# Reordering one turn of a pipelined audio layer: which TensorE steps stand next to which

**Profile.** One profiled execution on the slowest core, in us unless ns is written; L12 is line 12 of the kernel. 1 busy time (PEld: TensorE's weight loads), 2 busy tenths in 40 slices (PEclk: granted clock), 3 DMA queues, 4 the chain that ended last, 5 costly groups with the idle time before them and its releaser, 6 DMA issues.

```text
span 1379.1 us, 28946 instructions
## 1 busy us (share of the span) xinstructions
PE 1326.5 (96%) x11692; PEld 624.8 (45%) x11692; DVE 1081.9 (78%) x2428; ACT 875.9 (64%) x1192; POOL 415.9 (30%) x795
## 2 busy tenths in 40 slices
PE   5689999999999999999999999999999999999996
PEld 4334444444444444444444444444444444444432
DVE  5367888888888888888888888888888888888653
ACT  3346676766667676666667666666766666665653
POOL 3222323233323323332332333233233323321113
PEclk9789999999999999999999999999999999999998
DMA  3000000000000000000000000000000000000000
GB/s 88 9 9 10 9 2 13 14 13 14 14 9 6 13 14 13 14 13 7 8 14 13 13 14 14 4 11 14 14 13 14 14 2 13 14 9 6 6 9 8
DMA packets 40750, 17.67 MB, mean 13 GB/s; under 512 B 34726, under 2 KB 40102, under 8 KB 40552
## 3 DMA queue, kind: packets, MB, share of 16 engines
q1 hardware_dynamic: 39928, 14.74, 4.3%
q10 hardware_dynamic: 688, 1.07, 0.4%
HBM read 10.72 MB, written 4.06 MB: 11 GB/s over the span
## 4 chain that ended last, share of the span: by engine, by line
PE 92%; DVE 4%; ACT 2%; DMA 1%; issue 1%; POOL 0%; ACTq 0%; SPq 0%; POOLq 0%; DVEq 0%
PE psum L858 16%; PE psum L918 16%; PE psum L868 16%; PE psum L929 15%; PE psum L834 5%; PE psum L951 4%; PE psum L891 4%; PE psum L879 4%; PE psum L963 3%; PE psum L1035 2%; PE psum L1017 1%; PE psum L941 1%; DVE mx L621 1%; PE psum L828 1%; ACT hid L351 1%; PE psum L905 1%
## 5 line engine op out<-in xcount | busy, mean ns | idle before, releaser
L621 DVE TENSOR_REDUCE mx<-psum 128x4 f32<-128x992 f32 x256 | 297.5, 1184 | 115.7 <-PE psum L891 115.7
L332 POOL TENSOR_TENSOR tanh<-kq 128x28 f32<-128x28 f32 (+8 forms) x283 | 134.5, 475 | 563.8 <-PE psum L963 552.9
L364 ACT ACTIVATE prob<-psum 124x992 f32<-124x992 f32 x256 | 250.8, 1006 | 59.0 <-PE psum L868 58.0
L868 PE MATMUL psum<-g,nst 64*124 64x496 f32 x1024 | 260.9, 598 | 4.4 <-DMA g<-mneg 2.8
L351 ACT ACTIVATE hid<-psum 128x992 f32<-128x992 f32 x256 | 244.3, 995 | 25.4 <-PE psum L858 21.9
L858 PE MATMUL psum<-n2st,w 64*128 64x496 f32 x1024 | 250.8, 599 | 1.5 <-ACT n2st L394 0.9
L929 PE MATMUL psum<-prob,nn 124*64 124x496 f32 x1024 | 232.4, 585 | 0.7 <-ACT prob L364 0.7
L918 PE MATMUL psum<-hid,w 128*64 128x496 f32 x1024 | 232.2, 585 | 0.0
L315 POOL TENSOR_TENSOR yw<-yw 124x512 f32<-124x512 f32 x64 | 81.6, 1276 | 380.5 <-DVE yw L610 380.5
L358 ACT ACTIVATE yt<-psum,b 128x496 f32<-128x496 f32 x128 | 86.4, 675 | 127.5 <-PE psum L918 127.5
L370 ACT ACTIVATE ut<-psum 128x496 f32<-128x496 f32 x128 | 74.8, 585 | 139.8 <-PE psum L929 135.9
(11 more groups left out here) (116 smaller groups left out, 1600.8 us busy)
## 6 DMA issues: line engine op xcount, KB each, us to landing
xt<-in_xT SPq DMA_DIRECT2D x32, 128.0 KB, 2.8
xin<-in_x SPq DMA_DIRECT2D x32, 128.0 KB, 2.9
out<-res SPq DMA_DIRECT2D x32, 124.0 KB
const<-in_const SPq DMA_DIRECT2D x1, 524.0 KB, 5.8
hid<-in_W1T ACTq DMA_DIRECT2D x1, 512.0 KB, 7.5
w<-in_W2T SPq DMA_DIRECT2D x1, 512.0 KB
g<-mneg SPq DMA_DIRECT2D x32, 15.5 KB
den<-ut SPq DMA_DIRECT2D x32, 15.5 KB
```

The lines of the kernel that those rows point to most:

```text
L332: last = nc.gpsimd.tensor_tensor(t[:, :, 0:r + 1], q[:, :, 0:r + 1], k[:, 0:rows, r:r + 1].broadcast_to([128, rows, r + 1]), ALU.add)
L364: nc.scalar.activation(prob[0:HALF, prob_slot(p, i), :].rearrange("p (k n) -> p k n", k=2), banks_of(f"s{i}")[0:HALF, :, 0:PAIR], ACT.Exp) ...
L621: V.tensor_reduce(to[:, :, 2 * four:2 * four + 2, b], banks_of(f"mx{i}")[:, :, 0:PAIR].rearrange("p r (k s) -> p r k s", k=2), AX.X, ALU.m ...
L868: last = mm(banks_of(f"s{i}")[0:HALF, par, 0:PAIR], nst[rows, p % 2, b, tt, 0:HALF], g[rows, p % 2, 2 * four:2 * four + 2, b * TOKENS:(b + ...
```

**Timings so far.**

| | before |
|---|---|
| median of 3 runs | 1381.42 us (1379.97 to 1384.96) |
| profiled execution | 1380.93 us, span 1379.1 us |
| PE busy | 1326.5 us, 96% of the span, 11692 instructions |
| VectorE (DVE) busy | 1081.9 us, 78% |
| ScalarE (ACT) busy | 875.9 us, 64% |
| GpSimd (POOL) busy | 415.9 us, 30% |
| PE busy, in tenths, 40 slices of the span | 5689999999999999999999999999999999999996 |
| granted PE clock, in tenths | 9789999999999999999999999999999999999998 |
| chain of waits that ended last | PE 92%, DVE 4%, ACT 2%, DMA 1%, issue 1% |

**Reference program.**

```python
h = tok(x)                         # window attention: softmax over 9 places of tanh(q + k) . v, then a weighted sum
h = h + attn(layernorm(h))         # 8 heads of width 64 over 248 tokens, full softmax
h = h + ffn(layernorm(h))          # 8 experts, 64 -> 256 -> 64, relu, the top 2 by gate, weights by softmax

# attn:  q, k, val = v @ WQ, v @ WK, v @ WV;  A = softmax(q k^T * SCALE);  u = A val;  u @ Wout + bout
# ffn:   gate = x Wg^T + bg;  for e in range(8): h = relu(x W1[e]^T + b1[e]); out += combine[e] * (h W2[e]^T + b2[e])
```

**Change tried.** The order of the steps on PE, their lags and their banks are new, and the lists of the other four engines follow. No instruction is added or left out. The column-tiled groups of a turn are, with the row-tiled steps between them:

- before: `l2_0, rp` | `agg, rb1, rb0` | `op, av0, av1` | (`sc`) | (`scn`), `l2_1, av2, l2_3, l2_2` | `av3` | `mt` (joined to `l2_0, rp` of the next turn)
- after: `mt, l2_0, agg, rb1, rb0` | `op, av1, av0` | (`sc`) | (`scn`), `l2_1, l2_2, l2_3, av2` | `av3, rp`

The steps `l1_2, l1_5, l1_3, gate` move to the end of the turn before (lag 4 for 5), around and behind the output transposes `yn1`, `yn0`, with `l1_6` behind them at the head of the next turn. `mt` moves from the end of a turn to the second place of the next (lag 3 for 2), `rp` from the second place to the end of the turn before (lag 1 for 2).

```diff
@@ -31,15 +31,15 @@
 
 
 PE_STEPS = [
-    ("l2_0", 5, 3, 1), ("rp", 2, 4, 1), ("l1_6", 5, 5, 2), ("l1_5", 5, 2, 2), ("l1_3", 5, 0, 2), ("s0", 3, 4, 2),
-    ("gate", 5, 6, 2), ("agg", 2, 2, 1), ("rb1", 4, 0, 2), ("rb0", 4, 4, 2), ("kq", 0, 6, 2), ("s2", 3, 2, 2),
-    ("s1", 3, 0, 2), ("hn", 2, 4, 2), ("s3", 3, 6, 2), ("l1_2", 5, 2, 2), ("op", 4, 5, 1), ("av0", 3, 1, 1),
-    ("av1", 3, 4, 1), ("h2n", 4, 0, 2), ("nst", 2, 2, 2), ("l1_7", 5, 6, 2), ("l1_4", 5, 0, 2), ("s4", 3, 4, 2),
-    ("g1", 2, 2, 2), ("g0", 2, 6, 2), ("s7", 3, 0, 2), ("mx7", 2, 2, 2), ("sc", 1, 4, 1), ("s5", 3, 6, 2),
-    ("mx6", 2, 0, 2), ("mx1", 2, 4, 2), ("scn", 1, 3, 1), ("l2_1", 5, 2, 1), ("av2", 3, 6, 1), ("l2_3", 5, 5, 1),
-    ("l2_2", 5, 3, 1), ("mx0", 2, 0, 2), ("n2st", 4, 6, 2), ("s6", 3, 4, 2), ("mx5", 2, 2, 2), ("l1_1", 4, 6, 2),
-    ("mx4", 2, 0, 2), ("et", 1, 4, 1), ("l1_0", 4, 2, 2), ("mx3", 2, 6, 2), ("mx2", 2, 0, 2), ("av3", 3, 5, 1),
-    ("yn1", 5, 6, 2), ("yn0", 5, 0, 2), ("mt", 2, 2, 1)]
+    ("l1_6", 5, 2, 2), ("mt", 3, 7, 1), ("l2_0", 5, 4, 1), ("agg", 2, 7, 1), ("rb1", 4, 2, 2), ("rb0", 4, 0, 2),
+    ("kq", 0, 4, 2), ("s1", 3, 6, 2), ("s2", 3, 2, 2), ("hn", 2, 0, 2), ("s3", 3, 4, 2), ("s0", 3, 6, 2),
+    ("op", 4, 3, 1), ("av1", 3, 5, 1), ("av0", 3, 0, 1), ("h2n", 4, 4, 2), ("nst", 2, 1, 2), ("l1_7", 5, 6, 2),
+    ("s4", 3, 4, 2), ("l1_4", 5, 0, 2), ("g1", 2, 2, 2), ("g0", 2, 6, 2), ("s7", 3, 4, 2), ("mx6", 2, 1, 2),
+    ("sc", 1, 0, 1), ("s5", 3, 6, 2), ("mx7", 2, 4, 2), ("mx1", 2, 1, 2), ("scn", 1, 0, 1), ("l2_1", 5, 3, 1),
+    ("l2_2", 5, 4, 1), ("l2_3", 5, 5, 1), ("av2", 3, 3, 1), ("mx0", 2, 0, 2), ("n2st", 4, 6, 2), ("s6", 3, 4, 2),
+    ("mx5", 2, 2, 2), ("l1_1", 4, 6, 2), ("mx4", 2, 0, 2), ("et", 1, 4, 1), ("l1_0", 4, 2, 2), ("mx3", 2, 6, 2),
+    ("mx2", 2, 0, 2), ("av3", 3, 5, 1), ("rp", 1, 4, 1), ("yn1", 5, 0, 2), ("l1_2", 4, 6, 2), ("yn0", 5, 4, 2),
+    ("l1_5", 4, 2, 2), ("l1_3", 4, 0, 2), ("gate", 4, 5, 2)]
 LAG = {step: lag for step, lag, _, _ in PE_STEPS}
 BANK = {step: bank for step, _, bank, _ in PE_STEPS}
 PLACE = {step: n for n, (step, _, _, _) in enumerate(PE_STEPS)}
@@ -292,11 +292,11 @@
 
             set_up()
             for turn in range(TURNS):
+                stage(turn, 2, load_rows)
                 stage(turn, 0, load_columns)
+                stage(turn, 3, maxima)
+                stage(turn, 6, store)
                 stage(turn, 3, denominators)
-                stage(turn, 6, store)
-                stage(turn, 2, maxima)
-                stage(turn, 0, load_rows)
             for n in range(2):
                 sp.wait_ge(out_stored[n], 16 * (PAIRS // 2))
 
@@ -339,9 +339,9 @@
                 last.then_inc(t_summed, 1)
 
             for turn in range(TURNS):
-                stage(turn, 6, expert_sum, 1)
-                stage(turn, 6, expert_sum, 0)
                 stage(turn, 0, query_plus_key)
+                stage(turn, 5, expert_sum, 1)
+                stage(turn, 5, expert_sum, 0)
 
         @block.scalar
         def _(act):
@@ -448,42 +448,42 @@
             act.wait_ge(tok_loaded, 32)
             nc.scalar.activation(warm[:, :], tok[:, 0:1], ACT.Tanh)
             for turn in range(TURNS):
+                stage(turn, 5, norm2_cols)
+                stage(turn, 4, scores_exp, 6)
                 stage(turn, 5, relu, 1)
                 stage(turn, 1, window_tanh)
+                stage(turn, 4, attn_sums, 3)
                 stage(turn, 5, relu, 0)
-                stage(turn, 4, attn_sums, 3)
+                stage(turn, 5, relu, 2)
+                stage(turn, 5, relu, 5)
                 stage(turn, 3, maxima)
                 if turn == 3:
                     set_up_experts()
+                stage(turn, 5, relu, 6)
+                stage(turn, 5, relu, 3)
                 stage(turn, 5, expert_out, 0)
-                stage(turn, 5, relu, 6)
-                stage(turn, 5, relu, 5)
-                stage(turn, 5, relu, 3)
+                stage(turn, 0, keys_queries)
+                stage(turn, 3, scores_exp, 1)
+                stage(turn, 3, scores_exp, 2)
+                stage(turn, 3, scores_exp, 3)
                 stage(turn, 3, scores_exp, 0)
-                stage(turn, 0, keys_queries)
-                stage(turn, 3, scores_exp, 2)
-                stage(turn, 3, scores_exp, 1)
-                stage(turn, 3, scores_exp, 3)
-                stage(turn, 3, attn_sums, 0)
-                stage(turn, 5, relu, 2)
                 stage(turn, 3, attn_sums, 1)
                 stage(turn, 4, h2_rows)
                 stage(turn, 2, norm1_cols)
+                stage(turn, 3, attn_sums, 0)
                 stage(turn, 5, relu, 7)
+                stage(turn, 3, scores_exp, 4)
                 stage(turn, 5, relu, 4)
-                stage(turn, 3, scores_exp, 4)
                 stage(turn, 2, gram_out, 1)
                 stage(turn, 2, gram_out, 0)
                 stage(turn, 3, scores_exp, 7)
+                stage(turn, 5, gate_exp)
+                stage(turn, 5, expert_out, 1)
                 stage(turn, 3, scores_exp, 5)
-                stage(turn, 5, gate_exp)
                 stage(turn, 1, window_exp)
-                stage(turn, 5, expert_out, 1)
+                stage(turn, 5, expert_out, 2)
+                stage(turn, 5, expert_out, 3)
                 stage(turn, 3, attn_sums, 2)
-                stage(turn, 5, expert_out, 3)
-                stage(turn, 5, expert_out, 2)
-                stage(turn, 4, norm2_cols)
-                stage(turn, 3, scores_exp, 6)
 
         @block.vector
         def _(dve):
@@ -744,37 +744,37 @@
 
             set_up()
             for turn in range(TURNS):
-                stage(turn, 4, gate_scores)
-                stage(turn, 1, window_out)
-                stage(turn, 3, normalise, 1)
-                stage(turn, 3, normalise, 0)
-                stage(turn, 1, centre1)
-                stage(turn, 1, variance1)
-                stage(turn, 1, norm1)
-                if turn == 1:
-                    set_up_products()
-                stage(turn, 3, residual)
-                stage(turn, 4, gate_ranks)
-                stage(turn, 3, centre2)
-                stage(turn, 3, variance2)
-                stage(turn, 3, norm2)
+                stage(turn, 1, row_max, 6)
+                stage(turn, 0, score_rows)
                 stage(turn, 1, row_max, 7)
-                stage(turn, 0, score_rows)
-                stage(turn, 1, row_max, 6)
                 stage(turn, 0, softmax_shift)
                 stage(turn, 1, row_max, 1)
+                stage(turn, 4, gate_ranks)
                 stage(turn, 4, gate_weights)
                 stage(turn, 0, softmax_norm)
                 stage(turn, 1, row_max, 0)
                 stage(turn, 1, row_max, 5)
                 stage(turn, 1, row_max, 4)
+                stage(turn, 0, window_weights)
+                stage(turn, 1, row_max, 2)
                 stage(turn, 1, row_max, 3)
-                stage(turn, 1, row_max, 2)
-                stage(turn, 0, window_weights)
+                stage(turn, 0, band_weights)
                 stage(turn, 4, weigh, 1)
                 stage(turn, 4, weigh, 0)
-                stage(turn, 0, band_weights)
                 stage(turn, 2, invert)
+                stage(turn, 3, gate_scores)
+                stage(turn, 0, window_out)
+                stage(turn, 2, normalise, 1)
+                stage(turn, 2, normalise, 0)
+                stage(turn, 0, centre1)
+                stage(turn, 0, variance1)
+                stage(turn, 0, norm1)
+                if turn == 0:
+                    set_up_products()
+                stage(turn, 2, residual)
+                stage(turn, 2, centre2)
+                stage(turn, 2, variance2)
+                stage(turn, 2, norm2)
 
         @block.tensor
         def _(pe):
@@ -1065,47 +1065,45 @@
                 last.then_inc(filled[f"yn{half}"], 1)
 
             for turn in range(TURNS):
+                stage(turn, 5, layer1, 6)
+                stage(turn, 3, maxima)
+                if turn == 3:
+                    set_up_experts()
                 stage(turn, 5, layer2, 0)
-                stage(turn, 2, window_spread)
-                stage(turn, 5, layer1, 6)
-                stage(turn, 5, layer1, 5)
-                stage(turn, 5, layer1, 3)
-                stage(turn, 3, score, 0)
-                stage(turn, 5, gate)
                 stage(turn, 2, window_sum)
                 stage(turn, 4, inverses, 1)
                 stage(turn, 4, inverses, 0)
                 stage(turn, 0, keys_queries)
                 if turn == 0:
                     set_up()
+                stage(turn, 3, score, 1)
                 stage(turn, 3, score, 2)
-                stage(turn, 3, score, 1)
                 stage(turn, 2, h_rows)
                 if turn == 2:
                     set_up_products()
                 stage(turn, 3, score, 3)
```

(22 more changed lines are left out.)

**Forecast.** TensorE, 96% busy, was taken to set the time. One column-tiled group fewer in each of 32 turns saves 8 us, first and last turns unchanged within 2 us, giving 1373.5 us, 8 in 10 between 1365 and 1383.

**After the run.** Change in run time: -0.65%.

The kernel after takes 1371.93 us (median of 5 runs, 1371.61 to 1374.6), the kernel before 1381.42 us (five runs too, 1379.97 to 1384.96); the ratio is 0.9935, with a 95% interval of 0.9917 to 0.9952. The spans of the profiled executions differ by 1379.1 - 1369.8 = 9.3 us.

The account below looks back on a forecast made before the run.

Parts of the forecast that it names:

- TensorE sets its time: Whole kernel: TensorE, 96% busy, sets the time; only what stands between steps of unlike tiling can be saved.
- first and last turns: Start and end of the kernel: they keep their chains of waits, give or take 2 us.
- The saving of a turn: Each of 32 turns: one column-tiled group fewer saves 0.18 to 0.28 us, 6 to 9 us in all, taken as 8.
- the way back: Change from column-tiled back to row-tiled work on TensorE: put at 0 to 0.1 us.
- The narrow wait: Scores waiting for the negated maxima's DMA: 3.52 us needed, about 4.0 us of steps fill it, so it should just fit.
- The banks of the output transposes: Output transposes and steps among them: VectorE, 78% busy, empties the banks they take in time by some tenths.
- The strongest way to the other side: ScalarE late to the maxima or VectorE late with a bank: TensorE waits 0.5 us each turn, 1389 us; slower: 0.12.

**Why the prediction came out right in its total and wrong in its parts.**

The forecast was 1373.5 us for 1371.93 measured. That the kernel gets faster, and that TensorE sets its time, was right; two terms of the sum were off and made up for each other, so the closeness of the total is luck. Forecast were 8 us from the steady turns, and first and last turns that stay as they are within 2 us. Measured, with the run cut where both kernels have done the same work, the first turns (the fill) gave 5.1 us, 27 steady turns 3.0 and the end 1.3. The main cause of the gain is the fill.

**The saving of a turn was mis-sized.** The prediction took one change of tiling into column work at 0.18 us and the way back at 0 to 0.1, and multiplied one pair fewer by 32 turns to get 8 us. Measured, the steady turn fell from 40.33 to 40.22 us. The 0.18 was read where a first-layer step of four 496-column matmuls stands ahead of the projection, and only half of it is the change: the step's last pair of matmuls takes 0.51 us for 0.42, while its first pair, which takes 0.52, starts 0.05 us after ScalarE has emptied the bank it needs (703.446 and 703.393 us). A second reason is where the changes stood. The one that went away followed the gate, whose matmuls are small: the gate takes 0.43 us in both kernels, and only the token sum behind it fell, from 0.50 to 0.44. The way back behind the last attention sum gave 0.10 us (1.81 to 1.71), since the spread now follows it. Against this, the transposes of the maxima now follow a first-layer step, which takes 1.03 us where 0.83 is the undisturbed size: 0.10 for the change, 0.10 at its first pair, which stands behind the small gate and starts 0.05 us after its bank is free. The rest of the saving is 0.09 us from the broadcasts, most of it because their second half no longer waits for a bank that ScalarE empties late (free at 739.738, start at 739.791 in the kernel before), and 0.08 in the output transposes.

Two runs that moved the gate show the price of a pair. With the gate put between the second layer and the token sum, it cuts the new column-tiled group in two; with the gate ahead of that group it doesn't. A turn took 40.92 us in the first and 40.55 in the second, 0.37 us for one more pair of changes (medians 1395.64 and 1383.63 us), and the long steps ahead of the two changes were 0.09 and 0.10 us longer. So joining groups is worth much where long steps meet, more than the prediction took. This change removed its pair at a cheap place and gave part of the gain back by ending one more row-tiled stretch in a long step.

What a change does is to be seen in the weight loads. Two stretches of PE's weight loads (PEld), the first of the kernel before, where the token sum followed the gate:

```profile
738.78 0.42 PEld L941 LDWEIGHTS psum<-band,xin 128*64 128x64 f32 x8
```

and the kernel after, the transposes of the maxima and then the token sum:

```profile
730.09 0.14 PEld L828 LDWEIGHTS psum<-const,mx 128*64 128x64 f32 x2 [0.73 <-issue]
...
731.73 0.14 PEld L941 LDWEIGHTS psum<-band,xin 128*64 128x64 f32 x2 [0.27 <-issue]
```

The token sum's matmuls start at 732.14 after and their first weights are loaded at 731.73, 0.41 us ahead, under the second layer's last matmuls. Before, first load and first matmul both start at 738.78; so they do at the transposes after (730.09), where the loader had been idle for 0.73 us. At these changes the loads don't run ahead. The Trainium skill, "TensorEngine Tiling (Array Packing)", Key Properties, states that changing the tiling mode drains TensorE. By that rule each change ends the overlap of neighbours, and the traces agree, with 0.10 us on a long step ahead of one.

**The first and last turns didn't keep their chains.** The prediction allowed them 2 us either way; they gave 6.3 of the 9.3 us between the two profiled executions. This is the step of the prediction that missed most. Before, from the first transposes of the maxima to the first attention sum took 18.05 us, after 13.6. In the kernel before, the window spread waits 2.38 us for a bank that the experts' one-time products hold, and the score behind it another 0.79 us until VectorE has read the spread out of that bank, all at a granted clock of 0.50; in the kernel after the spread is done ahead of these transposes, under a wait that is there anyway. Two runs show that these are the causes. In the kernel before, with the products put in another bank and nothing else changed, that stretch took 15.6 us, and the time fell by 2.5 us (ratio 0.9983, 0.9974 to 0.9992) with the turn as it was. With the spread moved ahead of the transposes besides, it took 14.2 us, which is 3.9 of the 4.4 us saved; the last 0.6 is left to the rest of the order. The rows for these waits were in the trace of the kernel before; the prediction put no price on them.

**The narrow wait was judged rightly.** The prediction put 4.0 us between the maxima's transposes and the first scores for 3.5 needed. The scores start at 734.10, 4.01 us after 730.09, and in the steady turns PE never waits for that DMA. The maxima's wait of 2.75 us in an early turn went, as the scores come later in the turn, and one of 2.90 us for `xin` came in its place.

**The banks of the output transposes held, one of ScalarE's hardly.** The prediction found the banks that VectorE empties in time by some tenths, and no wait of that kind came: PE is marked idle for 0.2 us in 786 steady ones. But the first-layer step at the head of a turn starts 0.05 us after ScalarE has emptied the bank it shares with an earlier one. How narrow that is was seen when the gate was taken from between the two: PE waited 0.27 us in each turn, the steps ahead of the wait lost 0.16 us more, and the kernel was 11.7 us slower than after the change.

**The strongest way to the other side** was a wait of 0.5 us in each turn, at 1389 us. It didn't come with the change, but the run in which a first-layer step took the bank of a step just ahead was of that kind: 0.62 us in each turn and 1395.34 us.

Still open: of the 1.3 us at the end, 0.7 are in the first two turns without keys and queries (39.75 us each for 40.1), and why wasn't looked into. Neither was the 0.08 us of the output transposes. Whether the slow first pair of the step behind the gate comes from the gate's size or from the late bank is open too.

**What to carry to other kernels.**

Price a change of tiling by the steps that meet at it, not by a count: put small matmuls (a gate, a spread, transposes) where the tiling changes and keep the long ones inside a group. When a step is longer than its twin elsewhere, compare its start with the end of the instruction that empties its bank before giving the difference a name: a wait can hide where no idle time is marked. Before moving a small step, look which bank it gives another engine the time to empty. And in a kernel whose steady turns are full, read the first turns row by row, as one idle and half-clocked stretch there can be worth more than a tenth of a microsecond in every turn.

**What the hardware showed that was not expected.**

A change back into row tiling behind a long column-tiled step costs as much as the other way: 0.10 us on the step ahead (1.82 for 1.72 in the second layer when the gate stood behind it). And a short wait costs more than its length. With 0.27 us of marked wait ahead of a first-layer step, the two steps ahead of the wait took 1.88 us for 1.72: by the profile the last of them ran out with nothing started behind it. The step behind the wait then took 0.52 us for its first pair of matmuls, for 0.42 undisturbed. The same 0.52 stands where no idle time is marked, at steps that start 0.05 us after ScalarE has freed their bank.
